# One register addition for a weight's address, a fourth half tile for outputs, and transposed rows kept in memory

## The diff under test

A weight's address is now one register addition: the table holds the place in bytes, and a constant is added to it for each matmul. Before, the sum in elements and its double were formed in registers of their own for each step, and a constant was added to the double. There are four instead of three half tiles for outputs. The transposed slot rows of the first pass are stored in DRAM and loaded in the second pass, where the slot rows were loaded and transposed again. The diagonals of the first group are formed one at a time between the first evictions of values. At the start the later rows and weight panels wait for steps of the normalisation, and the zeroing of the slots is issued in three parts, three row tiles apart. Three panels of output weights are asked for later, behind two gathers.

```diff
@@ -211,6 +212,7 @@
         assert o <= RB
+        ys.append(at(RD + 14336, "ys3", 512, F32)[0])
         o = RD
...
@@ -371,12 +375,27 @@
+                def store_xTs(i):
+                    e.wait_ge(s_xte, 32 + i + 1)
+                    e.dma_start(out=xT_scr[i * 128:(i + 1) * 128, :],
+                                in_=xTs[i % 4]).then_inc(s_xst[i % 4], 16)
+
+                def reload_xTs(i):
+
+                    t = i - NT
+                    e.wait_ge(s_xst[t % 4], 16 * (t // 4 + 1))
+                    if i - 4 < NT:
+                        e.wait_ge(s_xst[i % 4], 16 * ((i - 4) // 4 + 1))
+                    e.wait_ge(s_hm, 8 * ((i - 4) // 2 + 1))
+                    e.dma_start(out=xTs[i % 4],
+                                in_=xT_scr[t * 128:(t + 1) * 128, :]).then_inc(s_xrl[i % 4], 16)
+
                 def reload_y(i):
                     t = i % NT
                     e.wait_ge(s_ye, 2 * (i - 1))
                     for nh in range(2):
                         j = 2 * t + nh
-                        e.wait_ge(s_yst[j % 3], 16 * (j // 3 + 1))
+                        e.wait_ge(s_yst[j % 4], 16 * (j // 4 + 1))
                         e.dma_start(out=yl[i % 2][:, nh * 512:(nh + 1) * 512],
@@ -386,7 +405,7 @@
                         e.dma_start(out=y_scr[nh][t * 128:(t + 1) * 128, :],
-                                    in_=ys[j % 3]).then_inc(s_yst[j % 3], 16)
+                                    in_=ys[j % 4]).then_inc(s_yst[j % 4], 16)
@@ -415,6 +434,8 @@
                 for n in range(1, 8):
+                    if n >= 4:
+                        e.wait_ge(s_ln, 2 * (n // 2) - 2)
                     e.dma_start(out=x_st[n], in_=xf[n * 128:(n + 1) * 128, :]).then_inc(s_x[n], 16)
@@ -428,23 +449,29 @@
                                 in_=xr[r * 128:(r + 1) * 128, :]).then_inc(s_fx[r % 2], 16)
-                    if r == 4:
+                    if r in (4, 7, 10):
+                        a = (r - 4) // 3
                         e.wait_ge(s_cst, 3)
-                        for a in range(3):
-                            e.dma_start(
-                                out=x_slots[a * 1664:(a + 1) * 1664, :]
-                                .rearrange("(n p) c -> p n c", p=128),
-                                in_=zero.unsqueeze(1).broadcast_to([128, 13, 1024])
-                            ).then_inc(s_zi, 16)
+                        e.dma_start(
+                            out=x_slots[a * 1664:(a + 1) * 1664, :]
+                            .rearrange("(n p) c -> p n c", p=128),
+                            in_=zero.unsqueeze(1).broadcast_to([128, 13, 1024])
+                        ).then_inc(s_zi, 16)
                 e.wait_ge(s_disp, 512)
                 load_slots(0)
                 load_slots(1)
                 load_slots(2)
                 load_slots(3)
+                store_xTs(0)
+                store_xTs(1)
                 for i in range(NSTEP):
-                    if i + 4 < NSTEP:
+                    if i + 4 < NT:
                         load_slots(i + 4)
                     store_y(i)
+                    if i + 2 < NT:
+                        store_xTs(i + 2)
+                    if NT <= i + 4 < NSTEP:
+                        reload_xTs(i + 4)
                     if NT <= i + 2 < NSTEP:
@@ -515,6 +542,8 @@
                 for i in range(4):
+                    if i > 0:
+                        e.wait_ge(s_ln, 2 * i)
                     e.dma_start(out=wqk0[:, i * 2048:(i + 1) * 2048],
@@ -547,19 +576,19 @@
                 e.dma_start(out=bo_r[0:1, :], in_=bo_h[:, :]).then_inc(m_bo, 16)
-                for i in range(3):
-                    e.wait_ge(s_yst[i], 16 * (2 * NSTEP // 3))
+                for i in range(4):
+                    e.wait_ge(s_yst[i], 16 * (2 * NSTEP // 4))
                 gather_y(0)
...
                     gather_y(p - 2)
-                for q in range(5):
+                gather_y(6)
+                for q in range(2):
                     wo_panel(q)
-                gather_y(6)
                 gather_y(7)
-                for q in range(5, 16):
+                for q in range(2, 16):
                     wo_panel(q)
@@ -619,38 +648,30 @@
-                cols = [b * 512 for b in range(16)]
-
                 def take_place(i):
-
                     r = e.alloc_register(f"place{i}")
                     e.reg_load(r, roff[0:1, i:i + 1])
-                    v = e.snap(r, donate=True, min_val=0, max_val=RING)
-                    return r, [v + b if b else v for b in cols]
-
-                def leave_place(r, at):
-                    for a in at:
-                        e.free_register(e.lower_val(a * 2))
-                    e.free_register(r)
-
-                def weights(k, v):
-                    return wp[k][:, bass.ds(v, 512)]
-
-                def free_address(k, at, n):
-                    v = at[n]
-                    if k == 0 and n:
-                        e.free_register(e.lower_val(v))
-                    e.free_register(e.lower_val(v * 2 + (SBUF0 + RA + k * 16384)))
+                    return r, e.snap(r, donate=True, min_val=0, max_val=2 * RING,
+                                     guaranteed_mod_val=0, out_of_modulus=1024)
+
+                def weights(k, v, n):
+                    return wp[k][:, bass.ds((v + n * 1024) // 2, 512)]
+
+                def free_address(k, v, n):
+                    e.free_register(e.lower_val(v + (n * 1024 + SBUF0 + RA + k * 16384)))
                 order = [(0, 0), (0, 1), (1, 0), (1, 1), (0, 2), (0, 3), (1, 2), (1, 3)]
-                def hidden(t, q, ats):
+                def hidden(t, q, vs):
                     x, c = order[q]
                     i, hq = 2 * t + x, 8 * t + q
-                    if c == 0:
+                    if c == 0 and i < NT:
                         e.wait_ge(s_xte, 32 + i + 1)
+                    elif c == 0:
+                        first = NT + (i - NT) % 4
+                        e.wait_ge(s_xrl[i % 4], 16 * ((i - first) // 4 + 1))
                     if q % 4 == 0:
...
@@ -685,9 +706,9 @@
                                          hT[x][:, c * 512 + f * 128:c * 512 + (f + 1) * 128],
-                                         weights(2 + c // 2, ats[x][n]),
+                                         weights(2 + c // 2, vs[x], n),
                                          start=(c == 0 and f == 0), stop=(c == 3 and f == 3))
-                            free_address(2 + c // 2, ats[x], n)
+                            free_address(2 + c // 2, vs[x], n)
                     if c == 3:
@@ -704,31 +725,28 @@
-                    (r0, at0), (r1, at1) = places
-                    ats = (at0, at1)
-                    hidden(t, 0, ats)
+                    (r0, v0), (r1, v1) = places
+                    vs = (v0, v1)
+                    hidden(t, 0, vs)
                     for q in range(1, 8):
-                        hidden(t, q, ats)
+                        hidden(t, q, vs)
                         hidden_transposes(t, q - 1)
                     if t == 0:
                         score_transposes()
-                    outputs(t, 0, ats)
+                    outputs(t, 0, vs)
                     hidden_transposes(t, 7)
-                    outputs(t, 1, ats)
-                    if t + 1 < NPAIR:
+                    outputs(t, 1, vs)
+                    if 2 * t + 2 < NT:
                         slot_transposes(2 * t + 2)
-                    outputs(t, 2, ats)
-                    outputs(t, 3, ats)
-                    if t + 1 < NPAIR:
+                    outputs(t, 2, vs)
+                    outputs(t, 3, vs)
+                    if 2 * t + 3 < NT:
                         slot_transposes(2 * t + 3)
-                    for q in range(4, 7):
-                        outputs(t, q, ats)
-                    leave_place(r0, at0)
-                    following = [take_place(2 * t + 2)] if t + 1 < NPAIR else []
-                    outputs(t, 7, ats)
-                    leave_place(r1, at1)
-                    if t + 1 < NPAIR:
-                        following.append(take_place(2 * t + 3))
+                    following = [take_place(i) for i in (2 * t + 2, 2 * t + 3) if i < NSTEP]
+                    for q in range(4, 8):
+                        outputs(t, q, vs)
+                    e.free_register(r0)
+                    e.free_register(r1)
                     return following
@@ -856,6 +874,8 @@
                     e.wait_ge(s_xtp, 32 + i + 1)
+                    if i >= 4:
+                        e.wait_ge(s_xst[i % 4], 16 * (i // 4))
                     e.copy(xTs[i % 4], xtp).then_inc(s_xte, 1)
@@ -910,9 +930,9 @@
                         e.activation(ate, atn, AF.Exp).then_inc(s_exp, 1)
-                    if t + 1 < NPAIR:
-                        evict_xTs(2 * t + 2)
-                        evict_xTs(2 * t + 3)
+                    for i in (2 * t + 2, 2 * t + 3):
```

(39 more changed lines are left out.)

## The program it belongs to

```python
xn = _layernorm(x)                                # x: (2, 8192, 1024)
q, k, v = (xn @ W + b for W, b in ((Wq, bq), (Wk, bk), (Wv, bv)))    # 4 heads of 1024
scores = einsum('bshd,bsgd->bshg', q, k) * (cos^2 + sin^2 of phase) / sqrt(1024)
attn = softmax(scores)                            # over the 4 heads of one token
s = (attn mixed with v, heads laid one behind the other) @ Wo + bo
logits = xn @ Wr.T                                # 8 experts, the best 2 of each token
gate = the two softmax weights, normalised
h = silu(einsum('btd,efd->btef', xn, W1))         # 4096 hidden per expert
y = einsum('btef,edf->bted', h, W2)
g = silu(sum of gate * y over the experts)
out = x + s * g
```

## Where the time went without the edit

| what | value |
|---|---|
| median of 3 runs | 2701.65 us (2543.1 to 2805.58) |
| profiled execution, its time | 2545.41 us |
| its span on the slowest core (core 3) | 2543.8 us; the others 2481.0 to 2541.0 |
| granted TensorE clock, mean of core 3 | 0.973 |
| TensorE matmul busy | 2354.3 us, 93% |
| VectorE / ScalarE / GpSimd busy | 703.8 / 583.3 / 465.2 us |
| chain that ended last | PE 75%, DMA 18%, issue 4%, DVE 2% |
| stores of output half tiles in that chain | 7% |
| first transposes of the kernel start at | 21.0 us |
| HBM over the span | 630 GB/s |

### One profiled run, no edit

One profiled execution on the slowest core, in us unless ns is written; L12 is line 12 of the kernel. 1 busy time (PEld: TensorE's weight loads), 2 busy tenths in 40 slices (PEclk: granted clock), 3 DMA queues, 4 the chain that ended last, 5 costly groups with the idle time before them and its releaser, 6 DMA issues.

```text
span 2543.8 us, 41580 instructions; the slowest of 8 cores (2481.0 to 2543.8 us)
## 1 busy us (share of the span) xinstructions
PE 2354.3 (93%) x12433; PEld 1084.7 (43%) x12433; DVE 703.8 (28%) x1092; ACT 583.3 (23%) x912; POOL 465.2 (18%) x501
## 2 busy tenths in 40 slices
PE   4998999988899999999979889999997899989999
PEld 2444444334344444444434444444443344434443
DVE  6444444521111111111111111111113333333231
ACT  4443443332112122112212112211221202011020
POOL 0000002412122222222212222222221211111210
PEclk9999999999999999999999989999998999999999
DMA  8273222567986876595589886888326785663927
GB/s 220 42 211 84 67 42 71 140 105 142 187 165 128 161 168 151 112 182 118 107 170 191 188 173 164 175 211 185 106 76 153 162 148 138 108 164 74 192 63 141
DMA packets 134762, 355.22 MB, mean 140 GB/s; under 512 B 47920, under 2 KB 48304, under 8 KB 124464
## 3 DMA queue, kind: packets, MB, share of 16 engines
q0 software_dynamic: 65312, 218.28, 48.6%
q1 hardware_dynamic: 69264, 134.29, 16.2%
HBM read 1534.41 MB, written 67.90 MB: 630 GB/s over the span
## 4 chain that ended last, share of the span: by engine, by line
PE 75%; DMA 18%; issue 4%; DVE 2%; ACT 0%; SPq 0%; DVEq 0%; POOL 0%; ACTq 0%; POOLq 0%
PE bank L660 18%; PE bank L686 18%; PE bank L806 16%; DMA y_scr<-ys 7%; PE bank L745 7%; PE bank L782 6%; PE bank L757 4%; PE bank L671 3%; DMA out<-zx 2%; PE bank L580 2%; DMA fx<-xr 1%; DMA xl<-x_slots 1%; DMA wp<-wg,tidx 1%; DMA yl<-y_scr 1%; DMA zx<-xr 1%
## 5 line engine op out<-in xcount | busy, mean ns | idle before, releaser
L660 PE MATMUL bank<-wp,xTs 128*128 x2496 | 658.4, 390 | 31.3 <-DMA wp<-wg,tidx 25.8
L686 PE MATMUL bank<-wp,hT 128*128 x2496 | 564.9, 380 | 0.8 <-DVE atn L1242 0.8
L487 POOL DMA_INDIRECT wp<-wg,tidx x312 | 308.4, 989 | 1092.5 <-PE bank L660 565.3
L806 PE MATMUL bank<-xT,wqk 128*128 128x512 bf16 x2048 | 457.7, 382 | 18.8 <-ACT qk L887 11.0
L660 PEld LDWEIGHTS bank<-wp,xTs 128*128 128x128 bf16 x2496 | 241.5, 99 | 359.0 <-issue 190.9
L909 ACT ACTIVATE hs<-bank 128x512 bf16<-128x512 f32 x312 | 186.2, 597 | 812.9 <-PE bank L660 696.1
L686 PEld LDWEIGHTS bank<-wp,hT 128*128 128x128 bf16 x2496 | 238.0, 98 | 260.0 <-issue 2.4
L806 PEld LDWEIGHTS bank<-xT,wqk 128*128 128x128 bf16 x2048 | 196.6, 98 | 264.9 <-issue 40.9
L1124 DVE COPY hT<-bank 128x512 bf16<-128x512 bf16 x312 | 130.6, 423 | 452.8 <-PE bank L671 450.0
L745 PE MATMUL bank<-wv_s,xT 128*128 128x512 bf16 x1024 | 246.9, 385 | 0.0
L887 ACT ACTIVATE qk<-bank,bqk 128x512 bf16<-128x512 f32 x256 | 175.3, 687 | 289.0 <-PE bank L806 281.3
(11 more groups left out here) (149 smaller groups left out, 805.2 us busy)
## 6 DMA issues: line engine op xcount, KB each, us to landing
y_scr<-ys SPq DMA_DIRECT2D x156, 256.0 KB
wo_s<-wo_p POOLq DMA_DIRECT2D x64, 512.0 KB, 8.5
xl<-x_slots SPq DMA_DIRECT2D x78, 256.0 KB
yl<-y_scr SPq DMA_DIRECT2D x78, 256.0 KB
wqk<-wqk_p POOLq DMA_DIRECT2D x7, 2048.0 KB, 14.3
x_slots<-xl SPq DMA_DIRECT2D x3, 3328.0 KB, 23.3
x_st<-xf SPq DMA_DIRECT2D x16, 512.0 KB, 19.4
fx<-xr SPq DMA_DIRECT2D x16, 512.0 KB, 4.1
```

Of the source, the lines that this page charges most:

```text
L487: e.indirect_dma_start(out=wp[k][:, b:b + 8192], out_offset=None, in_=wg[:, :], in_offset=bass.IndirectOffsetOnAxis(ap=tidx[:, c:c + 1], a ...
L660: m = e.matmul(hb[q % 2][:], xTs[i % 4][:, dc * 128:(dc + 1) * 128], weights(c // 2, ats[x][n]), start=(dc == 0), stop=(dc == 7))
L686: m = e.matmul(yk[2 * x + nh][:], hT[x][:, c * 512 + f * 128:c * 512 + (f + 1) * 128], weights(2 + c // 2, ats[x][n]), start=(c == 0 and f ...
L806: i = e.matmul(pj[k % 2][:], wqk[pan % 2][:, b * 1024 + din * 128:b * 1024 + (din + 1) * 128], xT[:, din * 2048 + g * 512:din * 2048 + (g ...
```

## Expected

The prediction took TensorE, busy for 93% of the span, to bound the kernel. Its gains summed to about 145 us, less 25 us given back, leading from the profiled 2545 us to 2425 us, range 2370 to 2490 us.

## On the chip

Change in run time: -3.9%.

| | before | changed kernel |
|---|---|---|
| profiled execution | 2545.41 us | 2426.42 us |
| its span on the slowest core | 2543.8 us | 2424.8 us (core 4) |
| median of the timed runs | 2623.58 us (4 runs, 2543.1 to 2805.58) | 2447.53 us (4 runs, 2426.42 to 2456.18) |
| ratio | | 0.9607, 95% interval 0.9502 to 0.9712 |

The median of before contains executions in which one die ran longer at a lower granted clock; the ratio leaves such runs out, here and in every experiment. By it the kernel is 3.9% faster, which is 100 us of the 2543.1 and 2545.51 us that the other two runs of before took. The profiled execution of the changed kernel is the fastest of its four runs.

What follows compares the result with a forecast made beforehand.

Steps and rivals of the forecast that it cites:

- The address term: Expert stage, first hidden chunks of a pair: one register addition per weight address saves 1.3 to 1.5 us in 39 pairs, 50 to 60 us.
- The half tile: Expert stage, output eviction: a fourth buffer takes 30 to 40 us of TensorE's waits and 10 to 20 us of lower clock.
- the third term: Slot tiles: transposing each once instead of twice drops 312 of 624 transposes, 24 us, counted as 17 us with overlap.
- The give-back of 25 us: Loss set against the gains: 39 added stores of 256 KB on a busy DMA, and a faster TensorE asking for weights sooner.
- The strongest rival: Transfers, not TensorE, set the pace; each microsecond saved is waited for weights instead, and time stays near 2530 us.
- the staggered loads: At the start and around the zeroing: staggering the loads gives 5 to 15 us.
- the diagonals one by one and the freed store: Mixing: they take most of the 39.3 us that it waits for evicted values, counted as 10 to 15 us.

## Review

### Why the prediction was right in direction and near in size, and wrong in one term

The kernel takes 2447.53 us at the median, with a ratio to the kernel before of 0.9607 (0.9502 to 0.9712). The prediction had 2425 us in a range of 2370 to 2490 us, counted from the profiled 2545 us, a gain of 120 us; 100 us were measured over the timed runs and 119 us between the two profiled executions. That the last number meets the forecast is in part luck: the profiled execution is the fastest of its four, and the last stage gave about 10 us more than forecast where a term of 17 us gave nothing.

**The main cause** is the single register addition together with the fourth half tile for outputs. With these two alone on the kernel before, the expert stage took 1263.2 us (median of the cores) instead of 1355.7 us, and the kernel 2460.4 us against 2563.2 us on the same chip; with the whole change the stage took 1267.1 us.

**The address term (50 to 60 us) was right in mechanism and too large for the part alone.** The prediction took the wider spacing of the first chunks of a pair, 1.3 to 1.5 us, times 39 pairs. The hidden matmuls' busy time fell by 56.5 us, from 658.4 us on core 3 to 601.9 us on core 4 (602.8 us on core 3), just as the spacing said. But the prediction took all of it as time gained. Done alone, the new addresses shortened the kernel by 34 us (ratio 0.9867, 0.9794 to 0.9939). TensorE then came sooner to the stall behind the stores: its waits for transposed hidden rows rose from 39.7 to 56.9 us, and those for weights by 5 us, and what is left of 56.5 us after these two is 34 us. With the fourth half tile in place, putting the old addresses back lengthened the expert stage by 43.1 us. These kernels also moved the loading of the table entries, which was not tried apart; the hidden matmuls' own idle time laid to issue was only 2.8 us before, which speaks against a large share for it.

**The half tile (30 to 40 us of waits, 10 to 20 us of lower clock) was right.** Alone it gave 56 us (ratio 0.9782, 0.9704 to 0.9859) and 46.9 us in the expert stage; taken out of the changed kernel it cost 57.9 us there. The waits it removes, 39.7 us at the median, explain most of it. The mean granted clock moved with it: 0.973 on both dies before, 0.979 and 0.977 with the fourth half tile alone, 0.979 on both in the changed kernel, 0.970 and 0.969 with three half tiles in it. By an estimate from these, 0.004 to 0.010 of some 2500 us, that is 10 to 25 us at the most, since part of the low clock can lie in the waits themselves. The clock can also be seen behind single waits. In the kernel before, a wait of 3.19 us for transposed hidden rows was followed by 3.6 us at a mean granted clock of 0.59. In the changed kernel 16 hidden matmuls that follow a wait of 5.40 us take 6.05 us instead of 3.62 us, at a mean granted clock of 0.58 over 5.9 us, between the levels of 1.2 and 2.4 GHz and near the lower. The Trainium skill, page "TensorE: Matmul & The Clock Gate", Part 1, states those two levels for TensorE, the lower as its default from which activity releases it. By that, a wait costs more than its length, and the trace agrees with 2.4 us on top of 5.40 us.

**The step that failed is the third term: 17 us for transposing each slot tile once.** The prediction counted the time of 312 transposes that TensorE no longer does. Taking the stored rows out of the changed kernel did not cost 17 us. Its ratio was 0.9571 (0.9484 to 0.9658) against 0.9607, and its expert stage 6.4 us shorter. The 312 transposes are indeed gone from TensorE, but what stands in their place falls on the transfers: waits for weights are 55.7 us with the stored rows and 40.5 us without, and waits for transposed hidden rows 13.4 us against next to nothing, because in the second pass VectorE waits 87.2 us instead of 29.7 us (core 4) for the reloaded outputs. The prediction had seen 39 more stores on a busy DMA, but priced them, with the faster demand for weights, as a general 25 us rather than against this term. In all three kernels that reload stored rows VectorE's waits for outputs are 54.0 to 84.1 us at the median of the cores, and in the five that don't 19.4 to 24.5 us. In one stretch of the changed kernel SyncE issued the reloads of outputs less than 1 us behind the row reloads, and 33 us or more before the additions that waited for them began, so they landed late and were not issued late. Whether the traffic as a whole held them, or the row reload ahead of them in the same queue, was not tried. The Trainium skill, page "DMA: Bandwidth & Descriptors", section "Issuing engines are not separate DMA queues", states that transfers of all issuing engines run on the same 16 DMA engines and interleave. That fits the runs: SyncE issues the rows and GpSimd the weights, and the waits for weights were 15 us longer with the rows than without. On core 4 the median store of outputs landed after 14.1 us with the stored rows and after 8.6 us without, at DMA shares of the expert stage of 0.82 and 0.79; but with the stored rows and three half tiles it was 7.7 us, so the rows alone don't set it.

**The give-back of 25 us was about right.** Waits for weights rose by 32.6 us at the median of the cores (23.1 to 55.7 us), some 15 us of it with the stored rows. The strongest rival, that weights would take back everything, fell: 32.6 us are well below the gain.

**The ends.** The first stage lost 11.5 us, within the 5 to 15 us forecast for the staggered loads. That term is well marked: the kernels with the staggered loads took 542.5 to 543.6 us for it, those without 552.9 to 555.2 us. The last stage lost 23.1 us where 10 to 15 us were forecast for the diagonals one by one and the freed store. The runs speak against that source. With the diagonals one by one but the old order of panels the stage took 610.0 and 628.6 us (new and old addresses), with the diagonals together 613.4 and 620.6 us. The four kernels in which the panels of output weights are asked for later took 597.5 to 601.8 us. The waits for evicted values go the same way: 31.9 and 40.6 us, then 34.9 and 41.2 us, and 18.5 to 24.3 us in the four. That points to the order of panels, which the prediction put at nothing; no kernel changed it alone.

**The level.** The terms were summed against the profiled 2545 us and not against the median of 2701.65 us known at the time. Held against that median, 2425 us would be a gain of 10%, and there was none of that size: the ratio rests on the runs of before at 2543.1 and 2545.51 us, and the kernel gained 3.9%. The 22 us between 2425 and 2447.53 us are less than the 30 us that the changed kernel's own runs spread over (2426.42 to 2456.18 us); they can't be laid to one term, though that of 17 us is the one that measured nothing.

### What to carry to other kernels

Count the register operations that a run-time address costs per matmul: if the spacing of matmuls is wider where they stand thickest, they are on the path, and scaling the table once does what each matmul had paid for. When a group of results is evicted in a burst, give it as many buffers as the burst has pieces; three buffers for four pieces made VectorE wait for a store, and TensorE behind it. Work moved from the busiest engine to transfers was no gain here, where the transfers already ended some of its waits, and gains of parts didn't add up: price each with the others in place.

### What the runs showed of the hardware that was not expected

Register operations on TensorE's queue are short, 32 to 36 ns at the median each, and yet they set the pace: with 4914 of them for the 2496 hidden matmuls, the extra ones in the first half of a pair's chunks, two of those chunks and their transposes took 5.34 us, and with 2496 of them 3.90 us. One operation for each matmul was hidden: 8 matmuls take 1.89 us with it, at a granted clock of 1.00.

One more buffer ended most of what VectorE's plain copies waited for stores (105.2 us over the span on core 3 before, 10.5 us in the changed kernel), while only 5 us came back as waits for weights when it was the only change. The transfer engines' share of that stage was 0.73 on core 4 before, so a late store did not mean that the next weights were late too.
